# A four-layer graph network: loads, norms and roots in other turns, and one product on GpSimd

## The diff under test

Five things. Dense: the first guess `gs` stands earlier in VectorE's turn, the Newton steps run in GpSimd's turn 5 in place of 6, ahead of that turn's indirect transfers, and the shifts wait for `b4` in place of `c2` (ScalarE waits for `c2` where it copies the ratio). Sum: the loads of `m`, `dc` and `attr` are issued three turns earlier. Heads: the last norm `x2` and its store come one turn later. Attention: the same for `x3`. Heads: the own term `Ho` is made by GpSimd in place of VectorE.

```diff
@@ dense, VectorE
-                    dve.wait_ge(*RO.at(j, "c2"))
+                    dve.wait_ge(*RO.at(j, "b4"))
...
+                if j := joint(now, 5):          # moved here, after v0, from the end of the turn
+                    s = j.slot % 2
+                    dve.wait_ge(*RO.at(j, "e2"))
...
+                    nc.vector.tensor_scalar(flat(rs[s][:, :, :, :]).bitcast(I32), flat(ve[s][:, :, :, :]).bitcast(I32),
+                                            -0.5, float(0x5f3759df), ALU.mult, ALU.add).then_inc(RV.sem, 1)
@@ dense, GpSimd
-                if j := joint(now, 6):
+                if j := joint(now, 5):
@@ dense, ScalarE
+                    act.wait_ge(*RO.at(root(i, 1), "c2"))
@@ sum, transfers
+                for n in range(AHEAD):          # AHEAD = 3
+                    load(Item(RING, NB, 0, n))
                 def turn(now):
-                    if i := now.back(0):
...
+                    if i := now.back(-AHEAD):
+                        load(i)
@@ heads
-        A = Steps(sm("heads_act", c), f"cy:{LAG} ex:{LAG + 1} T:4 hx:6 x2:{LAG + 6}")
+        A = Steps(sm("heads_act", c), f"cy:{LAG} ex:{LAG + 1} T:4 hx:6 x2:{LAG + 7}")
+        H = Steps(sm("heads_own", c), f"ho:{LAG - 2}")
@@ heads, transfers
                             sp.wait_ge(*V.at(old, "eq"))
+                            sp.wait_ge(*H.at(old, "ho"))
...
-                    if i := now.back(LAG + 7):
+                    if i := now.back(LAG + 8):
@@ heads, GpSimd (between the load of Xs and ve, rs)
+                    if i := now.back(LAG - 2):
+                        s = i.slot
+                        pool.wait_ge(*SM.A.at(SM.group(i.number // G), "xw"))
+                        pool.wait_ge(h_in[s], i.dma())
+                        if old := i.back(4):
+                            pool.wait_ge(*M.at(old, "ag"))
+                        nc.gpsimd.tensor_tensor(head(Ho[s % 4][:, :]), head(H1[s][:, :]), per_head(weights(i, 1, 0, HEADS)),
+                                                ALU.mult).then_inc(H.sem, 1)
@@ heads, VectorE
-                        dve.wait_ge(*V.at(i, "ho"))
+                        dve.wait_ge(*SM.A.at(SM.group(i.number // G), "xw"))
...
-                    if i := now.back(LAG - 2):
-                        s = i.slot
-                        dve.wait_ge(*SM.A.at(SM.group(i.number // G), "xw"))
-                        dve.wait_ge(h_in[s], i.dma())
-                        if old := i.back(4):
-                            dve.wait_ge(*M.at(old, "ag"))
-                        nc.vector.tensor_tensor(head(Ho[s % 4][:, :]), head(H1[s][:, :]),
-                                                per_head(weights(i, 1, 0, HEADS)), ALU.mult).then_inc(V.sem, 1)
@@ heads, TensorE
-                        pe.wait_ge(*V.at(i, "ho"))
+                        pe.wait_ge(*H.at(i, "ho"))
@@ heads, ScalarE
-                    if i := now.back(LAG + 6):
+                    if i := now.back(LAG + 7):
@@ attention
-        A = Steps(sm("att_act", c), f"cy:{LAG} AT:{LAG + 1} x3:{LAG + 8} rh:5")
+        A = Steps(sm("att_act", c), f"cy:{LAG} AT:{LAG + 1} x3:{LAG + 9} rh:5")
```

More of the change, by code:

```diff
@@ L551, in turn @@
                         .then_inc(V.sem, 1)
+                if j := joint(now, 5):
+                    s = j.slot % 2
+                    dve.wait_ge(*RO.at(j, "e2"))
+                    if old := j.back(2):
+                        first, second = Item(RING, PAIRS + 1, old.round, old.slot * B + 3), \
+                            Item(RING, PAIRS + 1, old.round, old.slot * B - 7)
+                        if first.fixed:
+                            first, second = last_of(old, 0), last_of(old, 1)
+                        dve.wait_ge(*(A.at(second, "rh") if second else A.at(first, "x1")))
+                    nc.vector.tensor_scalar(flat(rs[s][:, :, :, :]).bitcast(I32), flat(ve[s][:, :, :, :]).bitcast(I32),
+                                            -0.5, float(0x5f3759df), ALU.mult, ALU.add).then_inc(RV.sem, 1)
                 if i := now.back(11):
@@ L565, in turn @@
                     moments(i, 1)
[L566 to L577, removed]
             turns.run(dve, turn)
@@ L964, in edge_sum @@
     sb, ps, sm, NB, N = (g[n] for n in ("sb", "ps", "sm", "NB", "N"))
-    RING = 8
+    RING, AHEAD = 8, 3
     with ExitStack() as c:
@@ L997, in _, with load @@
             def _(sp):
-                def turn(now):
-                    if i := now.back(0):
[L1000 to L1012, removed]
+                def load(i):
+                    if i.number % AB == 0:
+                        s = i.number // AB
+                        if old := i.back(2 * AB + 1):
+                            sp.wait_ge(*V.at(old, "ef"))
+                        sp.dma_start(attr[s % 3][:, :, :], g["attr"][:, i.number:i.number + AB, :])\
+                            .then_inc(attr_in[s % 3], 16)
+                    if old := i.back(RING):
+                        sp.wait_ge(*M.at(old, "ag"))
+                    sp.dma_start(m[i.slot][:, :], g["MSG"][i.number * P:(i.number + 1) * P, :])\
+                        .then_inc(m_in[i.slot], 16)
+                    a = g["dst_cols"][i.number:i.number + 1, :]
+                    sp.dma_start(dc[i.slot][:, :], a.to_broadcast([P, P])).then_inc(cols_in[i.slot], 16)
+                for n in range(AHEAD):
+                    load(Item(RING, NB, 0, n))
+                def turn(now):
+                    if i := now.back(-AHEAD):
+                        load(i)
                     if i := now.back(7):
@@ L1451, in edge_heads @@
         slots = range(RING)
-        turns = Turns(RING, NB, LAG + 7)
-        V = Steps(sm("heads_vec", c), f"hw:{LAG} st:{LAG + 2} eq:{LAG - 1} ag:{LAG + 2} ho:{LAG - 2} u:{LAG + 1} "
+        turns = Turns(RING, NB, LAG + 8)
+        V = Steps(sm("heads_vec", c), f"hw:{LAG} st:{LAG + 2} eq:{LAG - 1} ag:{LAG + 2} u:{LAG + 1} "
                                       f"v:{LAG + 1}")
-        A = Steps(sm("heads_act", c), f"cy:{LAG} ex:{LAG + 1} T:4 hx:6 x2:{LAG + 6}")
+        A = Steps(sm("heads_act", c), f"cy:{LAG} ex:{LAG + 1} T:4 hx:6 x2:{LAG + 7}")
         M = Steps(sm("heads_mat", c), f"ag:{LAG} t:3 hs:5")
@@ L1768, in edge_attention @@
         slots = range(RING)
-        turns = Turns(RING, NB, LAG + 9)
+        turns = Turns(RING, NB, LAG + 10)
         V = Steps(sm("att_vec", c), f"eq:{LAG - 2} v:{LAG + 4} s1:4 st:{LAG + 4} s2:4 ag:{LAG + 4}")
-        A = Steps(sm("att_act", c), f"cy:{LAG} AT:{LAG + 1} x3:{LAG + 8} rh:5")
+        A = Steps(sm("att_act", c), f"cy:{LAG} AT:{LAG + 1} x3:{LAG + 9} rh:5")
         M = Steps(sm("att_mat", c), f"ca:{LAG} at:{LAG} h:{LAG + 2}")
@@ L1836, in turn @@
                         sp.dma_start(dc[s][:, :], a.to_broadcast([P, P])).then_inc(cols_in[s], 16)
-                    if i := now.back(LAG + 9):
+                    if i := now.back(LAG + 10):
                         sp.wait_ge(*A.at(i, "x3"))
@@ L2029, in turn @@
                             .then_inc(A.sem, 1)
-                    if i := now.back(LAG + 8):
+                    if i := now.back(LAG + 9):
                         s, pair, j = i.slot, i.number // 2 % 4, i.number % 2
```

## What the kernel has to compute

```python
edge_index = jnp.stack([src, dst])                      # 25000 edges, sorted by dst; x is 50000 x 256 f32
x = _layernorm(x + _L0_gnn_ref(x, edge_index, edge_weight, ...))   # pruned linear, weighted messages, segment sum
x = _layernorm(x + _L1_gnn_ref(x, edge_index, ...))                # GAT, 8 heads of 32, self loops, elu
x = _layernorm(x + _L2_gnn_ref(x, edge_attr_64, W, A, src, dst))   # attention over edges, one head
x = _layernorm(x + _L3_gnn_ref(x, ..., edge_type_16))              # messages summed per node, then a GRU cell
# the part of L1 that the last item of the change touches:
#   alpha = e / (den[dst] + 1e-16);  out = segment_sum(alpha[:, :, None] * h[src], dst)
# over the edges and one self loop per node; the self loop's term alpha_own * h[node] is the "own term"
```

## Where the time went without the edit

| what | value |
|---|---|
| time, median of 3 (lowest, highest) | 4620.99 us (4613.66, 4622.43) |
| the profiled execution: its own time, its span | 4619.19 us, 4617.4 us |
| busy in the span: TensorE, VectorE, ScalarE, GpSimd | 4025.0, 3766.2, 2678.6, 2675.9 us |
| sum: first and last load of `m` (198 of them) | 1139.2 and 1567.5 us |
| heads: first and last start of the own term `Ho` (198 of them) | 1642.0 and 2278.4 us |
| heads: ScalarE idle before `x2`, for VectorE's `nm` | 222.6 us, 97 times |
| attention: ScalarE idle before `x3`, for VectorE's `nm` | 80.1 us, 79 times |
| dense: GpSimd idle before its first root step, for VectorE's moments | 11.2 us, 3 times |
| heads: GpSimd's indirect load of `Xs`: mean, idle before all 198 | 1.039 us, 53.6 us |
| heads: GpSimd's `ve` and `rs`, once in two blocks: means | 0.266 and 0.714 us |

### One profiled run, no edit

How to read it: one execution, slowest core, us unless ns; L and a number is a source line. 1 busy time by engine, 2 the same in 40 slices (tenths; PEclk the granted TensorE clock), 3 DMA queues, 4 the chain that set the end, 5 groups by cost and what they waited for, 6 DMA issues and landing times. The chain is left out here.

```text
span 4617.4 us, 86358 instructions
## 1 busy us (share of the span) xinstructions
PE 4025.0 (87%) x18429; PEld 2735.0 (59%) x18429; DVE 3766.2 (82%) x12286; ACT 2678.6 (58%) x6395; POOL 2675.9 (58%) x3572
## 2 busy tenths in 40 slices
PE   6888888698888787777568997999989999999998
PEld 5777777576666565555235554666655555555554
DVE  6888888797666677788689996777768999999998
ACT  3777777797777655555335552000007777777776
POOL 6777777576444454443176654666645555555554
PEclk9999999898999999999579998999999999999999
DMA  6998555566999766666488885888865555555554
GB/s 147 198 193 189 193 196 197 162 206 192 281 284 286 221 173 183 183 180 181 125 216 253 251 221 177 245 240 238 240 206 149 161 161 161 159 162 163 162 160 122
DMA packets 739343, 902.23 MB, mean 195 GB/s; under 512 B 139399, under 2 KB 555142, under 8 KB 739052
## 3 DMA queue, kind: packets, MB, share of 16 engines
q1 hardware_dynamic: 612844, 661.10, 48.3%
q0 software_dynamic: 126208, 238.14, 20.0%
HBM read 633.79 MB, written 389.09 MB: 222 GB/s over the span
## 5 line engine op out<-in xcount | busy, mean ns | idle before, releaser
L2398 PE MATMUL o_pRZ<-whhT,o_x3T 128*128 128x512 f32 x1564 | 736.9, 593 | 0.0
L2363 ACT ACTIVATE o_xg<-gi_bias 128x1536 f32<-128x1536 f32 x196 | 287.6, 1468 | 627.3 <-PEq L190 627.3
L2315 POOL DMA_INDIRECT o_xg<-E,node_i x391 | 491.5, 1257 | 146.7 <-issue 107.9
L674 ACT ACTIVATE d_x<-d_v,d_nm,d_rs 128x256 f32<-128x256 f32 x782 | 405.0, 589 | 125.2 <-DVE d_nm L535 124.6
L755 PE MATMUL d_pH<-W1x,d_x1T 128*128 128x256 f32 x1564 | 404.1, 388 | 0.0
L2403 PE MATMUL o_pN<-whhT,o_x3T 128*128 128x256 f32 x1564 | 402.3, 380 | 0.0
L2398 PEld LDWEIGHTS o_pRZ<-whhT,o_x3T 128*128 128x128 f32 x1564 | 282.3, 191 | 197.8 <-issue 187.6
L2173 PE MATMUL gi_pRZ<-wihT,gi_aT 128*128 128x512 f32 x792 | 374.2, 595 | 0.0
L2403 PEld LDWEIGHTS o_pN<-whhT,o_x3T 128*128 128x128 f32 x1564 | 266.5, 190 | 149.8 <-issue 129.7
L1035 POOL DMA_INDIRECT sum_Xd<-in_x,dst_i x198 | 187.5, 947 | 233.9 <-DVE efeat L1131 157.9
L755 PEld LDWEIGHTS d_pH<-W1x,d_x1T 128*128 128x128 f32 x1564 | 275.3, 196 | 46.7 <-issue 2.2
(11 more groups left out here) (399 smaller groups left out, 11722.4 us busy)
## 6 DMA issues: line engine op xcount, KB each, us to landing
E<-gi_gi SPq DMA_DIRECT2D x198, 384.0 KB, 3.6
X<-d_x SPq DMA_DIRECT2D x195, 260.0 KB, 2.8
d_x<-in_x SPq DMA_DIRECT2D x195, 256.0 KB, 4.9
X<-d_x SPq DMA_DIRECT2D x195, 256.0 KB, 4.4
o_xg<-X SPq DMA_DIRECT2D x195, 256.0 KB, 4.8
out<-o_out SPq DMA_DIRECT2D x195, 256.0 KB, 2.9
X<-heads_x SPq DMA_DIRECT2D x198, 130.0 KB, 3.6
X<-att_x SPq DMA_DIRECT2D x198, 130.0 KB
```

Source lines behind the costliest of these rows:

```text
L674: last = nc.scalar.activation(place(into, i)[0:R, j, 0:D], place(frm, i)[0:R, j, :], ACT.Identity, bias=nm[s][0:R, k, n, j:j + 1], scale=r ...
L2315: nc.gpsimd.indirect_dma_start(out=xg[i.slot][0:R, j, :], out_offset=None, in_=rows4[:, :], in_offset=bass.IndirectOffsetOnAxis(ap=g["node ...
L2363: nc.scalar.activation(xg[i.slot][0:R, 0:G, D:4 * D], g["gi_bias"][0:R, :].unsqueeze(1).to_broadcast([R, G, 3 * D]), ACT.Copy)\
L2398: nc.tensor.matmul(pRZ[2 * s + j][0:R, :], lhs(i, j, k), g["whhT"][:, k, 0:2 * D], start=(k == 0), stop=(k == KC - 1))
```

## Timing with the edit

Run time went down by 1.0%.

The changed kernel takes 4573.48 us (median of 4 runs, 4569.62 to 4577.54) against 4617.94 us of the kernel before on the same chip (4 runs): a ratio of 0.9895, 95% interval 0.9883 to 0.9907. It is 44.5 us faster. Its profiled execution has a span of 4575.7 us against 4617.4 us.

What follows compares the result with a forecast made beforehand. Next bounds: TensorE and GpSimd in heads, GpSimd in dense, DMA in sum. Heads -85, sum -25, dense +8 and attention -5 make -107 us, so 4514 us, stated as 4512; range 4430 to 4580 us.

Steps and rivals of the forecast that it cites:

- the own term: Heads: making this product on GpSimd takes 0.39 us a turn from VectorE and costs GpSimd about 0.7 us.
- the 8 us for dense: Dense: GpSimd sets the pace, keeps its work and newly waits for the first guess; 8 us more.
- the 25 us for sum: Sum: of VectorE's 121 us wait for column loads only 25 us counted, as DMA engines are 92% busy.
- The later norm: Heads: one turn later, VectorE's wait of 0.58 us a turn for ScalarE's row copy, queued behind the norm, is gone.
- 85 us to both heads changes: Heads: later norm and own term on GpSimd together, 198 x 0.43 = 85 us less.
- a turn of 2.8 us: Heads: expected turn after the change, from 3.23 us, with TensorE and GpSimd as the next bounds.
- some 0.3 us a root: Dense: GpSimd's new wait for the first guess inside one turn, some 0.3 us for each of 52 roots.
- Attention: Attention pass, where VectorE is nearly full: 5 us less.
- its way to a slower kernel: Own term takes GpSimd 1.5 us or more, heads loses 35 us, dense 18: 4654 us; chance of slower 0.07.
- The faster case: Sum: should it not be held by DMA, the whole time falls to 4440 us.

## Review

### Why it is 44 us faster, and not 107

**What the time is made of.** The change made the kernel 44.5 us faster (ratio 0.9895, 0.9883 to 0.9907). Nearly all of the gain is one step: the last norm of the heads pass, moved one turn later. With that norm put back, and the rest of the change left in, the kernel was slower than before the change (ratio 1.0045). Two other parts of the change cost time: the own term on GpSimd 37 us of the heads pass (with it put back on VectorE the ratio was 0.9807 in place of 0.9895), and the new order of the roots 39 us in dense (with dense put back the ratio was 0.981). By stages, in us: later norm -105 (713.7 to 608.8), own term +37 (608.8 to 645.7), dense +39, sum -4, attention -8: together -41, as the spans have it (4617.4 and 4575.7).

**What was missed.** The forecast was -107 us. Against it dense came out 31 us worse, sum 21 and heads 17, and attention 3 us better. The steps that failed are the own term (its effect on VectorE's other operations was put at nothing), the 8 us for dense (39 measured) and the 25 us for sum (3.6 measured).

**The later norm: the mechanism was right, the size too small.** The prediction said that ScalarE's one-row copy, which the carry from block to block needs, stood in its queue behind a norm that on every second turn waited for a shift made at the end of VectorE's same turn. One turn later VectorE's wait for the copy fell from 115.5 us to 25.1, and the stage, with the own term still on VectorE, from 713.7 to 608.8 us. ScalarE's wait before the norm fell from 222.6 us to 20.8. The forecast gave 85 us to both heads changes together. It expected a turn of 2.8 us, and between the first and the last own term a turn came to 2.87 us; that is luck, as the norm gave 20 us more than both were to give, and the own term took 37 back.

**The own term on GpSimd: this step failed.** The prediction took 0.39 us a turn off VectorE, counted 0.7 us on GpSimd, and looked for the next bound in GpSimd's turn. The price was right (697 ns measured), but it was not what counted. What the prediction left out is what the product does to its neighbour. Beside it some of VectorE's operations got longer: `Hw` and `v`, which read two SBUF operands, went from 422 to 528 ns and from 413 to 499, the comparison `eq` from 274 to 362, while the statistics `st` stayed at 414 to 419. Over the whole of heads VectorE was busy for 571 us without the product against 541 us with it. The 30 us of busy time make most of the 37 us; the rest is idle time. Counted in the trace of the changed kernel, the 112 of 198 `Hw` that met no product of GpSimd took 404 to 425 ns, and the 86 that overlapped one took 665 ns on average. `u`, which reads one operand from PSUM (TensorE's result memory), got no longer: 416 ns before, 385 after. The timeline of the changed kernel shows one such meeting (start us, duration us):

```profile
1901.27 0.62 POOL L1566 TENSOR_TENSOR heads_Ho<-heads_H,heads_sxw 128x256 f32<-128x256 f32 x1
1901.30 0.88 DVE L1407 TENSOR_TENSOR_SCAN heads_sS<-heads_skeep,heads_sET,heads_ssw 128x127 f32<-128x127 f32 x1
```

The scan began 0.03 us after the product and took 0.88 us; in the kernel before it took 0.482 us on average. The Trainium skill, "SBUF — State Buffer", section "SBUF: two separate sides", says that VectorE and GpSimd share one pair of SBUF ports as an exclusive lock, and that the later one waits if VectorE's instruction has two SBUF inputs or runs in a two-port mode; the 0.88 against 0.482 us agrees with it in kind; that it is the ports, and nothing else that the two engines share, no run here shows. The Trainium skill, "Perfetto Trace Analysis", section "Optimizing Scalar/DVE Operations", warns that moving work between these two engines might not help; here it cost 37 us.

**Dense: the engine was named rightly, its loss was five times the estimate.** The prediction said that GpSimd sets the pace, since it hardly waits (11.2 us) while VectorE's 104 us of waiting are a symptom, and counted 8 us for GpSimd's new wait on the first guess. The stage lost 39 us. With only the Newton steps put back by a turn, 35 of them came back. VectorE's waiting is no measure of the loss: it waited 141.7 us at the first guess in the changed kernel, and with the Newton steps put back 68.7 us there and 30.4 us for the roots, about as much as the 104 us before the change. The account is GpSimd's own, from its groups in dense (busy us, mean ns, idle before; first the kernel before, then after):

```profile
L627 POOL TENSOR_SCALAR d_ve<-d_mv 128x8 f32<-128x8 f32 x156 | 55.1, 353 | 22.9 <-DVE d_mv L523 11.2
...
L637 POOL TENSOR_TENSOR d_y<-d_rs 128x24 f32<-128x24 f32 x52 | 18.6, 357 | 4.8 <-DVE d_rs L576 4.0
...
L655 POOL TENSOR_TENSOR d_rs<-d_rs,d_y 128x24 f32<-128x24 f32 x52 | 12.2, 235 | 4.3
...
L653 POOL TENSOR_SCALAR d_y<-d_y 128x24 f32<-128x24 f32 x52 | 10.9, 210 | 4.5
```

```profile
L637 POOL TENSOR_TENSOR d_y<-d_rs 128x24 f32<-128x24 f32 x52 | 34.3, 661 | 19.0 <-DVE d_rs L562 19.0
L627 POOL TENSOR_SCALAR d_ve<-d_mv 128x8 f32<-128x8 f32 x156 | 31.3, 201 | 21.7 <-DVE d_mv L523 10.0
L653 POOL TENSOR_SCALAR d_y<-d_y 128x24 f32<-128x24 f32 x52 | 27.5, 528 | 4.6
L655 POOL TENSOR_TENSOR d_rs<-d_rs,d_y 128x24 f32<-128x24 f32 x52 | 26.6, 512 | 4.3
```

The wait for the guess went from 4.8 to 19.0 us (+14); all operations of the roots together from 211.8 to 225.6 us (+14), three of them longer and the inputs of the guess (`d_ve`) shorter; the indirect transfers issued between them from 397.4 to 407.1 us (+10). The second item goes with the meeting of the two engines, now with GpSimd as the one held: between the guess and the end of the Newton steps VectorE runs its two-operand additions. The timeline of the changed kernel shows one such meeting:

```profile
475.85 0.69 DVE L568 SCALAR_TENSOR_TENSOR d_v<-d_ex,d_u 128x512 f32<-128x512 f32 x1
...
475.92 0.71 POOL L637 TENSOR_TENSOR d_y<-d_rs 128x24 f32<-128x24 f32 x1 [0.39 <-DVE d_rs L562]
```

A product of 24 elements that takes 0.22 us at its shortest took 0.71 us, to just past the end of VectorE's operation. Counted in the two traces, about as many root operations as before began under such an addition (142 before, 147 after, of 780), but they took 602 ns on average in place of 501; the others took 220 ns before and 217 after. The wait was foreseen, and some 0.3 us a root was near the 0.37 measured, but 52 of these make 16 us, not the 8 that were counted; the other 24 us were not foreseen. Of the indirect transfers' 10 us the cause is open. They stayed as long (408.7 us) with the Newton steps alone put back and took 397.6 us with all of dense put back, so they go with the earlier guess or the shifts' shorter wait; yet the stage was as long in both (1142.9 and 1142.4 us).

**Sum: the transfers were named rightly, and still 25 us were counted.** The loads came three turns earlier, VectorE's wait for the columns (121.2 us) went, and 132.1 us of waiting appeared at its next operation, behind ScalarE waiting for stores (87.9 us). With eight store buffers in place of four that wait went too, and the columns' wait came back with 93.4 us; the stage took 440.8 us against 440.2. With most column loads left out it fell to 353.5 us. So the stage is held by its transfers and not by their order or their buffers. The prediction took DMA engines at 92% as the reason to count little, and gave no working for the 25 us; the stage gained 3.6. Nor is it shown that the DMA engines were the limit: with most column loads left out they were busy all the time and moved 325 GB/s in place of 284. SyncE, which issues these transfers, did so without a pause in every one of these kernels, 366 to 378 of them in 200 us. A block needs about 4.2 issues, and leaving out the column load takes one away: an estimate from SyncE's 0.53 us an issue is 198 x 0.53 = 105 us, against 87 measured and 46 by the share of the bytes (64 of 608 KB of 440 us). To issue the loads earlier leaves the number of issues as it was. No run separated SyncE's issuing from the packets, whose number falls with it, or shows whether an issue is held up by the transfers ahead of it; a run that issues part of them from another engine was not made.

**Attention** was forecast at -5 us and came to -8.2, which was not tested further.

**The range and the other side.** The prediction gave 4430 to 4580 us, about a likeliest 4512, and its way to a slower kernel was a product of 1.5 us on GpSimd. The time of 4573.5 us stands near the range's upper end. The faster case, 4440 us if sum were not held by DMA, has no working: with all 121 us of the wait gained in place of 25, the forecast sum gives 4418 us, below the range. GpSimd came to cost the kernel time by another road: in heads not by its own length, but by what its product did to VectorE's operations, and in dense by its wait for VectorE and its own longer operations.

### What to carry to other kernels

A wait in a trace is worth its length only if what follows it is not held by something else: of three waits of 104 to 121 us that the change removed, one was worth 105 us (a chain through three engines was shortened), one 4 us (the transfers held the stage, whatever waited for them) and one less than nothing (VectorE, which waited, was not setting the pace). Before work is moved from VectorE to GpSimd, count not only what it takes there but also how often it will meet VectorE's operations with two SBUF operands, and look at VectorE's mean durations afterwards: here 394 ns taken off VectorE in each block came back as longer operations, and 30 us more. Look also at the engine that issues the transfers: where it never pauses, issuing the same transfers earlier gave 4 us.

### What the runs showed of the hardware

In sum the bytes alone did not set the time: with the column loads left out, 64 of 608 KB a block or a tenth of the bytes, the stage lost 87 of 440 us, and the rate rose from 284 to 325 GB/s. The number of packets in 200 us stayed (58840, 58767 and 58408), and so nearly did the number of transfers that SyncE issued (378, 376 and 366), one every 0.53 to 0.55 us without a pause. Which of the two sets the rate these runs do not separate, as each transfer brings its packets with it.

Between VectorE and GpSimd the loss depended on the operands: with GpSimd's product beside them, VectorE's `Hw` (two SBUF operands) went from 422 to 528 ns, while `st` stayed at 414 to 419 and `u`, with one operand in PSUM, went from 416 to 385.
